# Batch-0 preparation and TensorE's pauses: moved steps, and one unread product per score unit in two slots

**Profiler page.** The page is one execution under the profiler, slowest core; times in us unless marked ns, Lnnn a source line. Parts: engine busy times, 40 slices in busy tenths (PEclk is TensorE's granted clock), DMA queues, the critical chain, the costliest instruction groups (busy, mean ns, idle before and its releaser), DMA issues.

```text
span 399.8 us, 6671 instructions
## 1 busy us (share of the span) xinstructions
PE 349.7 (87%) x2375; PEld 240.1 (60%) x2375; DVE 272.2 (68%) x555; ACT 214.2 (54%) x385; POOL 233.7 (58%) x267
## 2 busy tenths in 40 slices
PE   1889898979679685999989999999999899999991
PEld 1778777868556342555455554544555379888881
DVE  4867597865776895669857798588876454676522
ACT  2666443473321384567755676566656773454450
POOL 6125855977761678567784687843312453657652
PEclk9999898998966699899999999999999999999998
DMA  8900000212605342324432254402100000101011
GB/s 266 289 5 1 1 2 0 55 26 79 199 21 163 106 128 79 101 66 148 147 92 71 68 158 137 144 18 47 36 3 3 1 2 0 54 2 52 0 54 56
DMA packets 24322, 28.78 MB, mean 72 GB/s; under 512 B 5088, under 2 KB 20448, under 8 KB 24288
## 3 DMA queue, kind: packets, MB, share of 16 engines
q1 hardware_dynamic: 24288, 28.33, 23.8%
HBM read 13.44 MB, written 11.53 MB: 62 GB/s over the span
## 4 chain that ended last, share of the span: by engine, by line
PE 39%; POOL 18%; DVE 7%; ACT 7%; DMA 6%; issue 5%; SPq 4%; POOLq 0%; DVEq 0%; ACTq 0%
PE bank L436 12%; PE bank L438 8%; PE bank L680 5%; DMA q_swap<-q_raw 5%; PE bank L440 4%; POOL hl L1416 3%; PE bank L665 3%; POOL parts L1398 3%; ACT pT L1259 3%; POOL q_swap L1400 3%; SPq L378 3%; PE bank L636 3%; POOL q_swap L1403 3%; DVE mneg L996 3%; POOL xn L1379 2%
## 5 line engine op out<-in xcount | busy, mean ns | idle before, releaser
L996 DVE TENSOR_REDUCE mneg<-bank 128x1 f32<-128x384 f32 (+3 forms) x176 | 106.7, 636 | 39.4 <-PE bank L641 38.8
L1259 ACT ACTIVATE pT<-bank 128x512 f32<-128x512 f32 x160 | 89.9, 595 | 43.0 <-PE bank L665 42.8
L1416 POOL TENSOR_TENSOR hl<-hf,hh 128x512 fp32r<-128x512 f32 (+1 forms) x48 | 63.1, 1316 | 64.5 <-ACT hh L1195 64.3
L636 PE MATMUL bank<-kst,qst 96*128 96x128 bf16 (+3 forms) x256 | 66.1, 319 | 7.7 <-DMA qst<-expand 3.1
L1467 POOL TENSOR_SCALAR_AFFINE_SELECT pT<-pT 128x512 f32<-128x512 f32 x64 | 39.8, 637 | 54.5 <-ACT pT L1259 54.4
L665 PE MATMUL bank<-qst,kst 99*128 99x512 bf16 (+3 forms) x256 | 61.3, 304 | 6.5 <-ACT pT L1259 4.0
L885 DVE SCALAR_TENSOR_TENSOR hf<-bank,s_gu,sg 128x512 f32<-128x512 f32 (+1 forms) x48 | 35.6, 744 | 37.8 <-ACT sg L1185 24.6
L436 PE MATMUL bank<-dh,hh 128*128 128x256 f32 (+1 forms) x192 | 49.1, 290 | 10.5 <-POOL hl L1416 10.5
L636 PEld LDWEIGHTS bank<-kst,qst 96*128 96x128 bf16 x256 | 23.5, 103 | 50.1 <-DVE mneg L996 25.8
L1195 ACT ACTIVATE hh<-hf 128x512 fp32r<-128x512 f32 (+1 forms) x48 | 30.2, 630 | 37.5 <-DVE hf L885 37.4
L440 PE MATMUL bank<-dh,hl 128*128 128x256 f32 (+1 forms) x192 | 47.3, 281 | 0.0
(11 more groups left out here) (147 smaller groups left out, 605.4 us busy)
## 6 DMA issues: line engine op xcount, KB each, us to landing
qst<-expand SPq DMA_DIRECT2D x16, 384.0 KB, 4.0
expand<-parts SPq DMA_DIRECT2D x12, 384.0 KB, 3.0
q_swap<-q_raw SPq DMA_DIRECT2D x24, 128.0 KB, 2.4
expand<-parts SPq DMA_DIRECT2D x12, 256.0 KB, 3.2
X<-L_attn_x_dram SPq DMA_DIRECT2D x1, 1536.0 KB, 9.5
expand<-parts SPq DMA_DIRECT2D x12, 128.0 KB, 3.5
kst<-expand SPq DMA_DIRECT2D x4, 384.0 KB, 3.6
out_dram<-X SPq DMA_DIRECT2D x3, 512.0 KB, 2.9
```

What stands on the lines that cost most here:

```text
L636: pe.matmul(acc[:, keys * a:keys * a + keys], qst[0:QROWS, 4 * g + h, P * j:P * j + P], kst[0:QROWS, b % 2, g, 0:keys], start=(a == 0), st ...
L996: dve.tensor_reduce(mneg[:, g % 2, heads[0]:heads[-1] + 1, j], acc[:, 0:keys * len(heads)].rearrange("p (a k) -> p a k", k=keys), AX.X, AL ...
L1259: act.activation(pT[:, g % 2, i, :], p_bank[w % P_BANKS][:, :], ACT.Exp, scale=float(HD) ** -0.5).then_inc(exp_done, 1)
L1416: pool.tensor_tensor(hl[0:rows, i, :], hf[0:rows, i % 2, :], hh[0:rows, i, :].bitcast(F32), ALU.subtract).then_inc(hl_done, 1)
```

**Old kernel.**

- time, median of 3: 404.87 us (400.84 to 405.74)
- profiled execution, its own time: 401.78 us
- its span: 399.8 us
- mean granted TensorE clock: 0.952
- TensorE busy: 349.7 us (87%)
- VectorE busy: 272.2 us (68%)
- GpSimd busy: 233.7 us (58%)
- ScalarE busy: 214.2 us (54%)

**Computes.**

```python
x = x + 0.5 * ffn(layernorm(x))     # silu(gate) * up, then down; 256 -> 704 -> 256
x = x + attn(layernorm(x))          # 16 query heads, 4 key heads of 16, rope, causal softmax
x = x + 0.5 * ffn(layernorm(x))
```

**Modification.** Steps of the preparation of batch 0, of the layer norms and of the low parts move to other places of the same engines' programs. In attention, the three-way split of the next batch's queries and keys (high, rest, middle, low) moves from units 4 to 7 to units 6 to 9 of its slot, so that the high part comes behind the copy of the row maxima (unit 5) in ScalarE's program. SyncE reads the next batch's first queries ahead of the row maxima of slot 2. In the first two slots of batch 0 TensorE gets 22 more matmuls (`keep_busy`), of 128x512 in bf16, whose results nobody reads.

```diff
--- before.py
+++ after.py
@@ -84,32 +84,32 @@
 MAXIMA_AT = 5
 
 
-SUMS_AT, STATS_AT, AGGR_AT, DEVIATION_AT = (1, 5), [(2, 0), (2, 2), (2, 4), (2, 6)], (2, 8), (3, 9)
+FIRST_SUMS_AT, SUMS_AT, STATS_AT, AGGR_AT, DEVIATION_AT = (0, 8), (1, 5), [(2, 0), (2, 2), (2, 4), (2, 6)], (2, 8), (3, 9)
 X_AT = [(0, 3), (0, 5)]
 KV_TILE, Q_TILE = 0, 1
 PROJECT_AT = [(0, 7), (1, 2), (2, 2)]
 V_AT = [(0, 10)]
 ROPE_AT = [[(pos + 1, i) for i in range(3)] for pos in range(TILES)]
-HIGH_AT = [(pos + 1, 4) for pos in range(TILES)]
-REST_AT = [(pos + 1, 5) for pos in range(TILES)]
-MIDDLE_AT = [(pos + 1, 6) for pos in range(TILES)]
-LOW_AT = [(pos + 1, 7) for pos in range(TILES)]
+HIGH_AT = [(pos + 1, 6) for pos in range(TILES)]
+REST_AT = [(pos + 1, 7) for pos in range(TILES)]
+MIDDLE_AT = [(pos + 1, 8) for pos in range(TILES)]
+LOW_AT = [(pos + 1, 9) for pos in range(TILES)]
 
 Y_AT = [(3, 5), (3, 7)]
 PROJ_AT = [(3, 9), (3, 10)]
 
 
 
-FIRST_X_AT = (2, 0)
-FIRST_PROJECT_AT = [(2, 1), (2, 2), (2, 3)]
+FIRST_X_AT = (2, 1)
+FIRST_PROJECT_AT = [(2, 2), (2, 2), (2, 3)]
 FIRST_V_AT = (3, 5)
-FIRST_HIGH_AT = [(2, 4), (3, 0)]
-FIRST_MIDDLE_AT = [(3, 0), (3, 2)]
-FIRST_KV_AT = [(2, 2), (2, 2), (2, 2), (2, 4), (3, 0)]
-FIRST_Q_AT = [(2, 5), (2, 5), (2, 5), (3, 1), (3, 2)]
+FIRST_HIGH_AT = [(2, 5), (2, 4), (3, 4)]
+FIRST_MIDDLE_AT = [(3, 0), (3, 0)]
+FIRST_KV_AT = [(2, 2), (2, 2), (2, 3), (2, 5), (3, 0)]
+FIRST_Q_AT = [(2, 3), (2, 3), (2, 3), (2, 5), (3, 0)]
 PROJECTIONS_ACT_AT = [(0, 3), (0, 4), (1, 1)]
-PROJECTIONS_POOL_AT = [(1, 1), (1, 2), (1, 5)]
-FIRST_ROPE_AT = [(3, 3), (3, 4), (3, 5)]
+PROJECTIONS_POOL_AT = [(1, 1), (1, 2), (2, 4)]
+FIRST_ROPE_AT = [(3, 1), (3, 2), (3, 2)]
 
 
 
@@ -410,9 +410,9 @@
                 if following:
                     swap(b + 1, Q_TILE + 1)
                     write(b + 1, Q_TILE)
+                    read_q(b + 1, 0)
                 max_rows(b, 2)
                 if following:
-                    read_q(b + 1, 0)
                     write(b + 1, Q_TILE + 1)
             max_rows(B - 1, 3)
 
@@ -694,11 +694,18 @@
                 def group(b, g):
                     return (KV * b + g) // KV, (KV * b + g) % KV
 
+                def keep_busy():
+
+                    pe.matmul(p_bank[1][:, :], ident_b[:, :], causal_b[:, :, :].rearrange("p a k -> p (a k)"),
+                              start=True, stop=True)
+
                 def iteration(b):
                     for slot, i in STEPS:
                         key = JOBS.get((slot, i))
                         if key and present(key[0], b):
                             job(b, key)
+                        if b == 0 and slot < 2:
+                            keep_busy()
                         if present("s", b):
                             scores(b, slot, i)
                         if i == MAXIMA_AT and live(b, slot - 1):
@@ -904,25 +911,25 @@
                         dve.tensor_tensor(part[:, 2, :], rot, part[:, 1, :], ALU.subtract).then_inc(ql_done[Q_TILE], 1)
 
                 def first_batch(c, i):
-                    if (c, i) == (1, 2):
+                    if (c, i) == (1, 3):
                         dve.wait_ge(x_done, PRIMED + X_PER_CHUNK)
                         row_stats(FIRST, 0)
-                    if (c, i) == (1, 3):
+                    if (c, i) == (1, 5):
                         row_sums(FIRST, 0)
-                    if (c, i) == (1, 5):
-                        for t in range(NT):
-                            normalize_tile(FIRST, 0, t, xa)
-                    if (c, i) == (2, 1):
+                    if (c, i) == FIRST_X_AT:
+                        low_x(FIRST, xah, xal)
                         row_stats(order(0, B - 1), B - 1)
                         row_sums(order(0, B - 1), B - 1)
                     for step, at in enumerate(FIRST_Q_AT):
                         if (c, i) == at:
                             first_q(step)
-                    if (c, i) == (3, 3):
+                    if (c, i) == (3, 1):
                         row_stats(B + 1, 1)
+                    if (c, i) == (3, 2):
                         row_sums(B + 1, 1)
-                    if (c, i) == (3, 5):
-                        normalize(B + 1, 1)
+                    if c == 3 and i in (3, 4):
+                        for t in (2 * i - 6, 2 * i - 5):
+                            normalize_tile(B + 1, 1, t)
 
                 def find_low():
                     dve.wait_ge(low_row_ready, 1)
@@ -935,11 +942,19 @@
                     nx = None if following is None else order(stage, c + 1)
                     ahead = (stage == 0 and c == 0) or (stage > 0 and c < B - 2)
                     hidden(n, 0)
+                    if stage == 0 and c == 1:
+                        row_sums(nx, following)
+                    if stage == 0 and c == 2:
+                        for t in range(NT):
+                            normalize_tile(FIRST, 0, t, xa)
                     for p in range(2 if c > 0 else 0):
                         add_down(stage, c - 1, p)
-                        if p == 0 and stage == 0 and (c, 0) == FIRST_X_AT:
-                            low_x(FIRST, xah, xal)
+                    if stage == 0:
+                        first_batch(c, 0)
                     hidden(n, 1)
+                    if stage == 0 and c == 1:
+                        for t in range(2):
+                            normalize_tile(nx, following, t)
                     if first:
                         dve.wait_ge(low_read, 4)
                         dve.tensor_reduce(low_rows[:, :], low_parts[:, :], AX.X, ALU.max).then_inc(low_rows_done, 1)
@@ -949,7 +964,10 @@
                     if stage == 0:
                         first_batch(c, 1)
                     hidden(n, 2)
-                    if following is not None and not first:
+                    if stage == 0 and c == 1:
+                        for t in range(2, NT):
+                            normalize_tile(nx, following, t)
+                    elif following is not None and not first:
                         normalize(nx, following)
                     if stage == 0:
                         first_batch(c, 2)
@@ -963,15 +981,13 @@
                     hidden(n, 4)
                     if following is not None:
                         low_x(nx, *x_parts(n + 1))
-                    if first:
-                        row_stats(nx + 1, c + 2)
-                    elif ahead:
+                    if ahead and not first:
                         row_sums(nx + 1, c + 2)
                     if stage == 0:
                         first_batch(c, 4)
                     hidden(n, 5)
                     if first:
-                        row_sums(nx + 1, c + 2)
+                        row_stats(nx + 1, c + 2)
                     if stage == 0:
                         first_batch(c, 5)
 
@@ -1051,7 +1067,7 @@
                             heads_out(b - 1, slot)
                         if present("x", b + 1):
                             n, c = b + B + 2, (b + 2) % B
-                            if (slot, i) == SUMS_AT:
+                            if (slot, i) == (SUMS_AT if b > 0 else FIRST_SUMS_AT):
                                 row_sums(n, c)
                             if (slot, i) in STATS_AT:
                                 tile_stats(c, STATS_AT.index((slot, i)))
@@ -1203,10 +1219,10 @@
                             copy_raw(0, pos, tr_bank[(0, 1, 0)[pos]])
                     if at == FIRST_V_AT:
                         copy_v(0, tr_bank[0])
-                    for pos in range(2):
+                    for pos in range(TILES):
                         if at == FIRST_HIGH_AT[pos]:
                             high_q(0, pos)
-                        if at == FIRST_MIDDLE_AT[pos]:
+                        if pos < 2 and at == FIRST_MIDDLE_AT[pos]:
                             middle_q(0, pos)
 
                 def chunk(c, following, first=False):
@@ -1289,7 +1305,6 @@
                         if i == MAXIMA_AT and live(b, slot - 1):
                             copy_max(b + (slot - 1) // KV, (slot - 1) % KV)
 
-                high_q(0, 2)
                 middle_q(0, 2)
                 def drain():
                     for slot, i in STEPS[:DRAIN_SLOTS * UNITS_S]:
@@ -1436,23 +1451,26 @@
                     rows = X[:, tiles(c, 2 * p, 2), :]
                     pool.tensor_tensor(rows, rows, delta[p][:, :, :], ALU.add).then_inc(x_done, 1)
 
-                deviations = {(0, 1): 1, (0, 5): 2, (1, 4): FIRST, (2, 1): B, (3, 4): B + 1} if stage == 0 else {(1, 5): 2 * B + 3}
+                deviations = {(0, 1): 1, (1, 0): 2, (1, 5): FIRST, (2, 1): B, (3, 2): B + 1} if stage == 0 else {(1, 5): 2 * B + 3}
 
                 def chunk(c):
                     for i in range(HT):
                         low_h(c + base, i)
+                        if (c, i) in deviations:
+                            deviation(deviations[(c, i)])
                         if i == 0 and c > 0:
```

(7 more changed lines are left out.)

**Effect.** Run time went down by 1.2%.

| | before | after |
|---|---|---|
| time, median | 402.86 us (399.08 to 405.74) | 396.76 us (393.07 to 396.96) |
| profiled execution, its own time | 401.78 us | 396.96 us |
| its span | 399.8 us | 395.0 us |
| mean granted TensorE clock | 0.952 | 0.968 |

The ratio is 0.9879, with a 95% interval of 0.9839 to 0.9919: about 1.2% faster, or 5 us, where 11 us had been forecast. The ratio compares fast executions alone, so it gives 5 us where the two medians differ by 6. The time lies in the forecast range.

What follows compares the result with a forecast made beforehand. No engine was taken as full: TensorE waits for others and its clock halves behind pauses. Gains of 3 + 1 + 4 + 2 + 1 = 11 us gave 394 us, 386 to 403 in 8 of 10 cases.

Steps and rivals of the forecast that it cites:

- The FFN term: First FFN stage, chunk 3: earlier rope of the third tile returns 3 of 9.1 us waiting, plus 1 us clock.
- The loop: Batch 0's attention: high part behind the copy of the maxima opens the chain of waits, 2 us a turn, 4 in all.
- The earlier read: Start of batch 1: removes most of TensorE's 3.1 us wait for queries, 2 us remaining as gain beside the loop.
- The products: First two slots of batch 0: 22 unread products cost 4.7 us, may save 2.5 us of slow clock; 1 us net.
- The way to the other side: Moved steps block chunk 2, pauses halve the clock, products cost 9.5 us: about 410 us; slower 0.07.

**Why the forecast had the direction right and was too large.**

The forecast was 394 us with a range of 386 to 403; the kernel took 396.76 us, about 5 us less than before where 11 us had been forecast. The likelier outcome named was a gain of over 2% (0.58); it was 1.2%. The sum is what failed: gains of four steps were added that do not add.

**The main cause.** The moves in chunks 1 and 2 of the first FFN stage give the measured gain. With these, a few steps moved to the first tile of chunk 3 and one earlier step of sums in attention, and nothing else of the change, the kernel took 396.96 us, ratio 0.9886 (0.985 to 0.9923), against 0.9879 for the whole change. (A run with the rest of the change and without them was not made.) Before, VectorE had long pieces of other work between the products that lead to TensorE's down products; one of them, from 49.74 to 55.38 us, held normalization and statistics (start, duration, engine, line, of the kernel before):

```profile
49.08 0.75 DVE L885 SCALAR_TENSOR_TENSOR hf<-bank,s_gu,sg 128x512 f32<-128x512 f32 x1 [1.65 <-PE bank L438]
49.74 3.89 DVE L820 TENSOR_SCALAR xn<-X,mean,rstd 128x256 f32<-128x256 f32 x4
53.56 1.40 DVE L793 BATCH_NORM_STATS2 stats<-X 128x6 f32<-128x256 f32 x4
55.08 0.38 DVE L800 BATCH_NORM_AGGREGATE mv<-stats 128x2 f32<-128x6 f32 x4
55.38 0.72 DVE L885 SCALAR_TENSOR_TENSOR hf<-bank,s_gu,sg 128x512 f32<-128x512 f32 x1
```

After, at most half of this normalization stands between two products:

```profile
45.06 0.75 DVE L892 SCALAR_TENSOR_TENSOR hf<-bank,s_gu,sg 128x512 f32<-128x512 f32 x1 [0.36 <-ACT sg L1201]
45.73 2.54 DVE L827 TENSOR_SCALAR xn<-X,mean,rstd 128x256 f32<-128x256 f32 x2
48.19 0.74 DVE L892 SCALAR_TENSOR_TENSOR hf<-bank,s_gu,sg 128x512 f32<-128x512 f32 x1
48.85 1.94 DVE L827 TENSOR_SCALAR xn<-X,mean,rstd 128x256 f32<-128x256 f32 x2
50.72 0.74 DVE L892 SCALAR_TENSOR_TENSOR hf<-bank,s_gu,sg 128x512 f32<-128x512 f32 x1
```

The last low part of chunk 2, which TensorE waits for, begins at 82.79 us instead of 88.14 us, and from 40 to 70 us the granted clock is 1.00 instead of 0.89. That clock is not the cause by itself: with batch 0's normalization alone moved behind a product, it was 1.00 too, and the kernel took 401.75 us, ratio 1.0016. Splitting the block alone gave 0.9947. Each of these two left pauses at later tiles: with the split, 3.8 us passed before the fifth low part of chunk 1; with the normalization moved, the first low part of chunk 2 came 4.9 us earlier and the fourth 0.8 us.

**The FFN term: nearly the right size, the wrong place.** The forecast put 3 us, and 1 us of clock, on rope coming earlier in chunk 3. There nothing came: with chunk 3's moves undone the kernel took 396.96 us, as said above. In chunk 3 two steps of rope now stand ahead of a low part that TensorE needs (GpSimd of the kernel after),

```profile
97.11 1.29 POOL L1415 TENSOR_TENSOR q_swap<-q_swap,cs 128x512 f32<-128x512 f32 x1
98.47 1.26 POOL L1418 TENSOR_TENSOR q_swap<-parts,q_swap 128x512 f32<-128x512 f32 x1
99.69 1.31 POOL L1431 TENSOR_TENSOR hl<-hf,hh 128x512 fp32r<-128x512 f32 x1
```

and TensorE waits 2.9 us for it, with the clock at 0.54 from 100 to 115 us. (In three other runs with the same program up to there and the same wait of 2.9 us the clock of this stretch was 0.66, 0.77 and 0.89, so how long it stays low differs from execution to execution.) From the last low part of chunk 2 to that of chunk 3 it took 20.5 us before and 22.6 us after, so chunk 3 gave 2.1 us of the 5.35 us back. The pause was moved, not removed.

**The loop: opened as forecast, but the next limit was another, and the gain never reached the end.** In batch 0's attention ScalarE's high part waited for rope, the copy of the row maxima stood behind it, and the next swap, which rope awaits, behind that. The forecast said that a later high part opens this loop and wins 2 us in each of two turns, with VectorE and TensorE then setting the pace. The turns fell from 9.76 to 7.77 us and from 10.69 to 8.85 us, as the high part no longer stands ahead of the copy of the row maxima; with the attention moves (the later split and the earlier read of the next queries) undone the second was 10.7 us again. But GpSimd is then the limit: from 131.6 to 155.8 us it has no gap of more than 0.2 us (busy 9.54 of 10 us from 140 to 150 us), and its normalization for batch 2 comes last in its program. TensorE comes to the transposes of these rows at 150.3 us and waits 5.0 us; behind that the clock is 0.50, and what the loop had won is spent. That this hides the gain is shown by a pair of runs: with the normalization two units earlier the kernel took 389.66 us with the attention moves (ratio 0.9728) and 395.2 us without (0.9845). In its old place the two are 396.76 us (0.9879) and 395.12 us (0.9884). So the moves are worth some 5 us, but only when the rows come in time.

**The earlier read: no gain of its own seen.** The forecast counted as gain 2 of the 3.1 us that TensorE waited for the queries of batch 1. That wait did vanish, and the wait for the rows stood behind it. A wait that ends is worth only the distance to the next one, and this could be read in TensorE's program of before:

```profile
160.45 0.61 PE L636 MATMUL bank<-kst,qst 96*128 96x128 bf16 x4 [3.10 <-DMA qst<-expand]
...
164.22 0.60 PE L592 MATMUL bank<-ident,xn 128*128 128x128 f32 x4
```

GpSimd made these rows from 159.13 to 163.97 us, so they were done 3.5 us after the wait for the queries ended at 160.45 us, and 0.25 us before their transposes began. No run undid the earlier read alone, so its share in the attention moves is open.

**The products: no gain seen.** The forecast counted 1 us net for the 22 unread products in the first two slots of batch 0. Without them the kernel took 396.97 us, ratio 0.9904 (0.9848 to 0.996), and its clock from 108 to 123 us was 1.00 all the same. Without the products and without the attention moves the clock was 0.50 from 113 to 118 us, and with the products put back 1.00; the times, 396.01 and 395.12 us, are not told apart. So products may hold the clock where the attention moves do not shorten the pauses; one trace of each does not show it, and no time came of it.

**The way to the other side** was that the moved steps block chunk 2 and new pauses halve the clock. One such pause did come in chunk 3, of 2.9 us, and one in attention, of 5.0 us, but neither undid the 5 us of chunks 1 and 2. The Trainium skill, "TensorE: Matmul & The Clock Gate", section "HAM oscillation — how this bites in real kernels", tells of waits for DMA between stretches of matmuls, behind which TensorE starts the next stretch at low clock. Read so, the pause at the start of batch 1 costs twice, and the trace agrees: 0.50 behind 5.0 us, and over 5 us came back when the wait fell by 2.4 us and the clock stayed up.

**What to carry to other kernels.**

When a change opens a wait, look up in the trace of before what becomes ready next on the same engine, and count only the distance to that; gains of two stages add only if the second one's next limit moves too. Where several engines run fixed programs, long side work on one of them should be cut and spread between the steps that feed the matmuls, all pieces of a stretch together, since one piece alone only shifts the pause. An engine that becomes busy 9.5 of 10 us, as GpSimd here, is the next limit: put what others wait for first in its program.

**What was not expected of the hardware.**

At the start of batch 1 the clock was 0.50 from 156 to 158 us behind a wait of 5.0 us, and stayed at 1.00 behind one of 2.6 us at the same place; with the 2.4 us of waiting the time fell by over 5 us. With the products left out the wait there was 5.1 us, and the clock was 0.50 from 150 to 155 us. In chunk 3 it fell at a wait of 2.9 us, and stayed low for longer in some executions than in others (0.54 to 0.89 from 100 to 115 us), so the length of the wait alone is no rule.

GpSimd's subtraction of the rest took 2.37 us at one place in the kernel before, beside three two-input operations of VectorE of 0.67, 0.68 and 1.53 us, and 1.16 us elsewhere (start, duration, GpSimd before):

```profile
85.80 2.37 POOL L1407 TENSOR_TENSOR q_swap<-q_swap,parts 128x512 f32<-128x512 f32 x1
...
115.29 1.16 POOL L1407 TENSOR_TENSOR q_swap<-q_swap,parts 128x512 f32<-128x512 f32 x1
```

The Trainium skill, "SBUF — State Buffer", section "Terms", says that VectorE and GpSimd share a pair of ports that one of them holds for a whole instruction while the other is blocked. The two rows agree with that, though no run here took the neighbour away.
